# Two 16-head attentions: scores contracted over 32 rows in four row groups, V kept in the array in 32-column groups while the probabilities stream

## The chip, the core and the metric

One core of one Trainium2 chip runs the whole network in one launch. Five engines work side by side: TensorE (PE in the profile, its weight loads PEld), VectorE (DVE), ScalarE (ACT), GpSimd (POOL) and SyncE (SP), which here only issues DMAs. They meet through semaphores. The metric is the device time of the launch in microseconds (us); lower is better. Three executions of the kernel before give a median of 1485.47 us.

## What is computed

Sixty-four sequences of 64 tokens with 128 channels pass six blocks, each with a residual and a layer norm ahead of it: a cross attention with two heads, a one-head self attention, an expert feed-forward, **a cross attention with 16 heads on a context of 128 tokens, a self attention with 16 heads on 65 keys (a global token and the 64 tokens)**, and a mixture of eight experts. The change concerns the two bold blocks (stages 4 and 5 below):

```python
Q = (query @ Wq + bq).reshape(B, N1, 16, 8).transpose(0, 2, 1, 3)
K, V = ...                                   # likewise, from the context (stage 4) or from xg (stage 5)
att = softmax(einsum('bhqd,bhkd->bhqk', Q, K) * SCALE, axis=-1)
out = einsum('bhqk,bhkd->bhqd', att, V)
x = x + out.transpose(0, 2, 1, 3).reshape(B, N1, 128) @ Wo + bo
```

In stage 5 the mask lets the first 63 queries see the 64 keys of block 0 and the last query all 65, since the global token shifts the keys by one. All arithmetic here is fp32, apart from the small bf16 mask product.

## The kernel before

**Units and slots.** A unit is one sequence in one of the two blocks: 64 units in stage 4, 64 in stage 5, in one software pipeline that runs through both (`run_slots`). Each engine has a function for one slot `c` (`pe_slot`, `dve_slot`, `act_slot`, `pool_slot`); in slot `c` unit `c` gets its scores, unit `c-1` its exponentials and transposes, unit `c-2` its product with V, unit `c-3` the transpose of its output. Two units are a pair (one tile of 128 tokens), which is normalised, projected and written back together; `b = c % 2` says which of the two slots of a pair this is. The order on each engine is the order written in its function, and the waits are written out by hand.

**One unit.** Eight head pairs `h` (`HP = 8`) of 2 x 8 channels.

- GpSimd spreads the queries: `big` gets, for each of 16 heads, all 64 queries with every channel outside the head set to 0 (L483, 128 x 1024 elements).
- TensorE makes the scores (L1271): eight products, each with 128 masked queries (2 heads x 64) as the weights and the keys `kT4` streaming, contracted over all 128 channels. They fill the two banks of `wide[b]`; the other unit has the other two banks. In stage 5 two products of one row (L1268, bf16) put the mask there first.
- VectorE takes the row maxima (L941) and subtracts them (L944, two instructions), ScalarE takes the exponentials (L617).
- TensorE transposes the eight 128 x keys blocks (L1301) into two banks, ScalarE copies them to `probsT` (L634, two halves).
- TensorE multiplies by V (L1307): eight products, each with 128 columns of `probsT` as the weights and 17 columns of `vaug` streaming, 16 channels and a column of ones, so that column 16 is the softmax denominator. Transposes of unit `c-1` and products of unit `c-2` alternate in the instruction stream.
- VectorE takes the reciprocals of the 128 x 8 denominators (L954) and multiplies (L958, two instructions of 64 x 64) into `on4`.
- TensorE transposes `on4` (L1288), ScalarE copies it to `oT4` and adds the bias of V (L624, L627), and TensorE projects a pair with `wo4` or `wo5` (L1324, two products). ScalarE copies the result to `ysb` (L648), GpSimd adds it to the tile (L477).

A pair also has its normalisation (L731), its transpose (L1318), the projections of Q and K (L1335, L1336 or L1338, L1339) and of V (L1352), their copies (L609 to L613, L599), and its statistics (L965). An fp32 product is two instructions in the trace, a transpose one.

The PSUM buffers before are eight banks: `wide[0]` and `wide[1]` (scores, two banks each), `T_ps` (transposes, two banks), `A_ps` (all projections and turned tiles) and `O_ps` (products with V).

Of the kernel before, what the change touches and what calls it, by code (L numbers as in the profile page):

```python
# [13 lines left out]
P = 128  # L14
# [16 lines left out]
E = 8  # L31
# [20 lines left out]
def perceiver_kernel(nc, x, ctx, ctxT, mask, cols, rows, br, iota8, ident, headmask, sel2, qneg, e64, esel,  # L52
                     w_kv0, w_qkv0, w_o0, w_qkv1, w_r2, w_down2, w_up2, b_up2,
                     w_q4, w_k4, w_v4, w_o4, w_qkv5, w_o5, w_r6, w_gate6, w_up6, w_down6, b_down6, out):
    with ExitStack() as stack:
# [12 lines left out]
        wide = [stack.enter_context(nc.psum_tensor(f"wide{s}", [P, 2, 512], F32)) for s in range(2)]  # L68
# [30 lines left out]
        hm_sb = sb("hm_sb", [P, 2 * HP])  # L99
        sel2_sb = sb("sel2_sb", [2, P], BF16)  # L100
        qneg_sb = sb("qneg_sb", [1, P], BF16)
        e64_sb = sb("e64_sb", [1, 4 * (S + 1)], BF16)
# [16 lines left out]
        wo5 = sb("wo5", [P, 2, C])  # L119
# [10 lines left out]
        def pairs(name, shape, dt=F32):  # L130
# [29 lines left out]
                 (hm_sb[:, :], headmask), (qneg_sb[:, :], qneg), (e64_sb[:, :], e64), (esel_sb[:, :], esel),  # L160
                 (wdown2[:, :], w_down2), (wup2[:, :, :], w_up2),
                 (bup2[:, :], b_up2), (wq4[:, :], w_q4), (wk4[:, :], w_k4), (wv4[:, :], w_v4), (wo4[:, :, :], w_o4),
                 (wqkv5[:, :], w_qkv5), (wo5[:, :, :], w_o5), (wr6[:, :], w_r6), (wgu6[:, 0:E * FC * P].rearrange("p (a b) -> p a b", b=P), w_gate6),
# [3 lines left out]
        LATER = 16 * len(later)  # L167

# [45 lines left out]
        vaug = pairs("vaug", [P, 2, HP, 17])  # L214
        on4 = pairs("on4", [P, P])
        oT4 = pairs("oT4", [P, 2, P])
        ysb = pairs("ysb", [P, C])
        S_ps = wide
        T_ps = bank[0]
        A_ps, O_ps = bank[1]  # L220
        mst = pairs("mst", [2, M], BF16)
# [67 lines left out]
        def live(c):  # L289
            return 0 <= c < UNITS  # L290
# [71 lines left out]
        def _(sp):  # L362
# [25 lines left out]
        def _(pool):  # L388
            nc.gpsimd.memset(neg_half[:, :], -0.5).then_inc(consts, 1)
            pool.wait_ge(consts, 1)  # L390
# [73 lines left out]
            for s in range(2):  # L464

                nc.gpsimd.memset(vaug[s][:, :, :, 16:17], 1.0).then_inc(d_ones, 1)
                nc.gpsimd.memset(on4[s][:, HP * HD:P], 0.0).then_inc(d_ones, 1)  # L467

            def pool_slot(t, c, k):
# [37 lines left out]
        def _(act):  # L507
# [83 lines left out]
            act.wait_ge(d_ones, 4)  # L591
            def act_slot(t, c, k):
                u, b, here = 4 * t + c, c % 2, 2 * t + c // 2
                par = (c // 2 + 1) % 2
                if b == 0 and live_pair(c // 2):

                    keys = KEYS[which(k, c)]
                    act.wait_ge(d_vp, here + 1)
                    nc.scalar.activation(vaug[1 - par][0:keys, :, :, 0:16],  # L599
                                         A_ps[0:keys, 0:2 * P].rearrange("p (b h d) -> p b h d", b=2, d=16),  # L600
                                         ID).then_inc(d_v, 1)
# [16 lines left out]
                if live(c - 3):  # L618
                    act.wait_ge(d_oT, u - 2)
                    dst = oT4[(c - 3) // 2 % 2]  # L620
                    if which(k, c - 3) == 0:

                        for h in range(2):
                            ins = nc.scalar.activation(dst[:, h, (1 - b) * S:(2 - b) * S], A_ps[:, 384 + h * S:384 + (h + 1) * S],  # L624
                                                       ID, bias=col(BV4H + h))
                    else:
                        ins = nc.scalar.activation(dst[:, :, (1 - b) * S:(2 - b) * S],  # L627
                                                       A_ps[:, 384:512].rearrange("p (h q) -> p h q", h=2), ID)
                    ins.then_inc(d_oTs, 1)
# [885 lines left out]
```

## Time and profile before

| what | us |
|---|---|
| three executions | 1481.9, 1485.47, 1485.57 |
| median | 1485.47 |
| profiled execution: span from the first to the last instruction | 1482.7 |
| PE busy / PE weight loads busy in the span | 1392.3 / 1220.0 |
| DVE / ACT / POOL busy in the span | 863.3 / 675.3 / 477.1 |
| mean granted TensorE clock (1.0 is full) | 0.956 |

The profiled execution has no other time than its span; what lies around the span (the launch, the end) is the difference to the executions, some 3 us to the median. The 128 slots of stages 4 and 5 lie between 451 and 1140 us. Busy time of PE is modelled from pipelined instructions and says little of how full the array is; what an instruction costs is read from the start of it to the start of the next.

### The profile page before, as it was taken

What the parts mean: (1) busy time and instruction counts of PE and PEld (TensorE: products, weight loads), DVE (VectorE), ACT (ScalarE), POOL (GpSimd) and SP (SyncE); (2) the same over time, 40 slices, a digit from 0 to 9 for tenths busy, and PEclk for the clock granted to TensorE, in tenths of its full rate; (3) what the DMA queues carried; (4) which work ended last, traced back from release to release, by engine and by line L of the source; (5) the groups of instructions that cost most, each with busy time, mean ns of one, the idle gap of its engine ahead of it and who ended that gap; (6) DMA issues with size and microseconds to landing.
All of it is one profiled execution on the core that took longest, in us unless ns stands there. A gap on an engine that the chain in (4) does not pass through costs nothing.

```text
span 1482.7 us, 30705 instructions
## 1 busy us (share of the span) xinstructions
PE 1392.3 (94%) x10851; PEld 1220.0 (82%) x10851; DVE 863.3 (58%) x2353; ACT 675.3 (46%) x1531; POOL 477.1 (32%) x426
## 2 busy tenths in 40 slices
PE   2799999786999999999999999999998799999998
PEld 1577777564669999999999999999997688888887
DVE  6677776586435666666674444444444555555555
ACT  1355555243215666666665444444443233333332
POOL 3655555410024445444463534444350000000000
PEclk9899999796999999999999999999996699999999
DMA  8000000000000000000000000000000000000000
GB/s 287 1 1 0 0 0 1 1 1 0 1 0 11 10 11 8 11 11 8 11 4 2 1 0 0 0 0 0 0 1 1 1 8 7 7 7 7 7 0 15
DMA packets 9148, 16.32 MB, mean 11 GB/s; under 512 B 1873, under 2 KB 6402, under 8 KB 8716
## 3 DMA queue, kind: packets, MB, share of 16 engines
q1 hardware_dynamic: 9100, 15.69, 3.1%
q8 instruction: 30, 0.49, 0.1%
q14 instruction: 18, 0.15, 0.0%
HBM read 13.58 MB, written 2.10 MB: 11 GB/s over the span
## 4 chain that ended last, share of the span: by engine, by line
PE 86%; DVE 9%; issue 1%; POOL 1%; ACT 1%; DMA 0%; DVEq 0%; SPq 0%; ACTq 0%; POOLq 0%
PE wide L1271 16%; PE bank L1301 10%; PE bank L1307 9%; PE wide L1403 8%; PE bank L1394 4%; PE bank L1396 4%; PE bank L1395 4%; PE bank L1324 2%; PE wide L1249 2%; PE bank L1140 2%; PE bank L1352 2%; PE bank L1142 2%; PE wide L1152 2%; DVE big L788 1%; PE wide L1268 1%
## 5 line engine op out<-in xcount | busy, mean ns | idle before, releaser
L483 POOL TENSOR_TENSOR big<-xT,hm_sb 128x1024 f32<-128x1024 f32 x128 | 240.7, 1902 | 331.0 <-ACT xT L609 155.4
L1307 PEld LDWEIGHTS bank<-vaug,probsT 128*128 128x128 f32 (+1 forms) x2048 | 299.4, 200 | 0.0
L1307 PE MATMUL bank<-vaug,probsT 128*128 128x17 f32 (+1 forms) x2048 | 295.8, 225 | 0.0
L1301 PE MATMUL bank<-id_sb,probs 128*128 128x128 f32 (+1 forms) x1024 | 288.9, 299 | 0.6 <-ACT probs L617 0.5
L941 DVE TENSOR_REDUCE sm<-wide 128x8 f32<-128x1024 f32 (+1 forms) x128 | 123.2, 962 | 224.0 <-PE wide L1271 223.9
L1271 PE MATMUL wide<-kT,big 128*128 128x128 f32 (+1 forms) x2048 | 252.9, 277 | 0.0
L1271 PEld LDWEIGHTS wide<-kT,big 128*128 128x128 f32 x2048 | 238.8, 192 | 13.7 <-issue 13.7
L634 ACT ACTIVATE probsT<-bank 128x512 f32<-128x512 f32 (+1 forms) x256 | 152.2, 595 | 149.9 <-PE bank L1301 149.9
L1301 PEld LDWEIGHTS bank<-id_sb,probs 128*128 128x128 f32 (+1 forms) x1024 | 176.6, 173 | 6.2 <-issue 5.5
L672 ACT ACTIVATE probs<-bank,cols_sb 128x512 f32<-128x512 f32 x128 | 87.9, 687 | 199.5 <-PE bank L1396 199.5
L1035 DVE SCALAR_TENSOR_TENSOR probs<-bank,cols_sb,probs 128x512 f32<-128x512 f32 x128 | 96.1, 751 | 140.9 <-ACT probs L672 140.9
L1403 PEld LDWEIGHTS wide<-wdown,probs 128*128 128x128 f32 x1024 | 135.3, 193 | 11.5 <-DVE probs L1035 0.9
L1403 PE MATMUL wide<-wdown,probs 128*128 128x128 f32 x1024 | 136.2, 276 | 0.7 <-DVE probs L1035 0.7
L944 DVE TENSOR_TENSOR probs<-wide,sm 128x512 f32<-128x512 f32 (+1 forms) x256 | 131.5, 555 | 4.4
L1394 PE MATMUL bank<-feat_hi,w_hi 128*128 (+1 forms) x256 | 112.6, 440 | 0.3 <-DVE rl_all L995 0.3
L617 ACT ACTIVATE probs<-probs 128x1024 f32<-128x1024 f32 (+1 forms) x128 | 108.2, 846 | 0.5 <-DVE probs L944 0.4
L1396 PE MATMUL bank<-feat_hi,w_lo 128*128 (+1 forms) x256 | 101.5, 397 | 0.0
L1395 PE MATMUL bank<-feat_lo,w_hi 128*128 (+1 forms) x256 | 101.1, 395 | 0.0
L731 DVE TENSOR_SCALAR xn<-x_sb,mean,rstd 128x128 f32 (+1 forms) x192 | 73.4, 416 | 3.9 <-POOL on L467 2.1
L1041 DVE SCALAR_TENSOR_TENSOR x_sb<-wide,route,x_sb 128x128 f32 (+1 forms) x256 | 71.5, 343 | 1.3 <-PE wide L1403 1.3
L424 POOL TENSOR_TENSOR sm<-sm,neg_half 128x8 f32<-128x8 f32 x32 | 52.6, 1643 | 47.4 <-DVE sm L758 47.4
L395 POOL TENSOR_TENSOR rstd<-st_v,neg_half 128x8 f32<-128x8 f32 (+1 forms) x14 | 36.3, 2591 | 97.7 <-DVE st_v L705 97.7
(222 smaller groups left out, 2290.3 us busy)
## 6 DMA issues: line engine op xcount, KB each, us to landing
ctx_sb<-in_ctx SPq DMA_DIRECT2D x4, 768.0 KB, 9.0
ctxT_s<-in_ctxT SPq DMA_DIRECT2D x32, 96.0 KB, 1.9
x_sb<-in_x SPq DMA_DIRECT2D x4, 512.0 KB, 7.3
out<-x_sb SPq DMA_DIRECT2D x8, 256.0 KB, 2.0
wgu<-in_w_gate SPq DMA_DIRECT2D x1, 1024.0 KB
wgu<-in_w_up SPq DMA_DIRECT2D x1, 1024.0 KB
wdown<-in_w_down SPq DMA_DIRECT2D x1, 1024.0 KB
wqkv<-in_w_qkv SPq DMA_DIRECT2D x3, 192.0 KB
```

The costliest lines, as they stand in the source:

```text
L483: nc.gpsimd.tensor_tensor(big[par][:, b, :, :], xT[par][:, 256 + b * S:256 + (b + 1) * S].unsqueeze(1).to_broadcast([P, 2 * HP, S]), sprea ...
L617: nc.scalar.activation(probs[1 - b][:, :, 0:keys], probs[1 - b][:, :, 0:keys], EXP).then_inc(d_exp, 1)
L634: nc.scalar.activation(probsT[1 - b][0:keys, 4 * half:4 * half + 4, :], T_ps[half][0:keys, :].rearrange("p (h q) -> p h q", q=P), ID).then ...
L941: v.tensor_reduce(sm[b][:, 0:HP].rearrange("p (c h) -> p c h", c=2), sc, AX_X, MAX).then_inc(d_nmx, 1)
L944: ins = v.tensor_tensor(probs[b][:, 4 * h:4 * h + 4, 0:keys], sc[:, h, :, :], spread(sm[b][:, 4 * h:4 * h + 4], keys), SUB)
L1271: ins = mm(S_ps[b][:, h // 4, h % 4 * keys:(h % 4 + 1) * keys], big[c // 2 % 2][:, b, 2 * h:2 * h + 2, :], kT4[c // 2 % 2][:, b * keys:(b ...
L1301: ins = nc.tensor.transpose(T_ps[h // 4][0:keys, h % 4 * P:(h % 4 + 1) * P], probs[1 - b][:, h, 0:keys], ident_ap)
L1307: ins = mm(O_ps[:, h * 17:(h + 1) * 17], probsT[b][0:keys, h, :], vaug[(c - 2) // 2 % 2][0:keys, b, h, :], start=True, stop=True)
L1394: mm(bank[k % 2][i][:, :], w_hi[:, chunk], hi, start=True, stop=False)
L1395: mm(bank[k % 2][i][:, :], w_hi[:, chunk], lo, start=False, stop=False)
L1396: ins = mm(bank[k % 2][i][:, :], w_lo[:, chunk], hi, start=False, stop=True)
L1403: ins = mm(wide[0][:, e % 2, j * C:(j + 1) * C], hf[k % 2][:, j * P:(j + 1) * P], wdown6[:, k, :], start=(f == 0 and j == 0), stop=(f == F ...
```

## The change

- **Scores.** Queries and keys of each group of four heads lie in 32 rows. The scores are eight products of 32 rows (two for each row group `g`, four groups), each with 128 masked queries as the weights, into `quad`, four banks, one for each row group. There is one such buffer; the scores of the next unit wait for the subtraction of this one (`d_sub`). GpSimd's masked queries shrink to four heads' patterns, 128 x 256 elements. In stage 5 four products of two columns (bf16, 32 rows) set the mask.
- **Product with V.** 32 columns of V (four heads) are the weights of a column group, and 2 x 128 columns of `probsT` stream; four such products give `O_ps[:, 0:256]`, turned already, with rows and head blocks that belong together and others that don't. Four more with 32 columns of ones give the denominators in `O_ps[:, 256:512]`, spread over all rows.
- **After it.** VectorE takes 128 x 256 reciprocals and multiplies 128 x 256 elements in one instruction. The transpose of `on4` and ScalarE's `oT4` copies are gone. The output projection is four products for a pair, with weights `wom4`, `wom5` that are 0 where rows and blocks don't belong together.
- **Order.** The product with V follows all the transposes of its slot; the output projection moves ahead of them.
- **Setting up.** 36 more small DMAs write `wom4`, `wom5` and the mask rows, after GpSimd has cleared them; before stage 4, TensorE and VectorE fold the bias of V through `wo4` into the bias row.

```diff
-        wide = [stack.enter_context(nc.psum_tensor(f"wide{s}", [P, 2, 512], F32)) for s in range(2)]
+        quad = stack.enter_context(nc.psum_tensor("quad", [P, 4, 512], F32))
+        wide = [quad[:, 2 * s:2 * s + 2, :] for s in range(2)]
...
+        spread_rows = [(wom[h * HD:(h + 1) * HD, h % 4, :], src[h // 2 * HD:(h // 2 + 1) * HD, h % 2, :])
+                       for wom, src in ((wom4, w_o4), (wom5, w_o5)) for h in range(2 * HP)]
+        spread_rows += [(qneg_sb[32 * g:32 * g + 1, :], qneg) for g in range(4)]
...
 # gpsimd, pool_slot
                     nc.gpsimd.tensor_tensor(
-                        big[par][:, b, :, :],
-                        xT[par][:, 256 + b * S:256 + (b + 1) * S].unsqueeze(1).to_broadcast([P, 2 * HP, S]),
+                        qm[par][:, b, :, :],
+                        xT[par][:, 256 + b * S:256 + (b + 1) * S].unsqueeze(1).to_broadcast([P, 4, S]),
                         spread(hm_sb[:, :], S), ALU.mult).then_inc(d_qm, 1)
...
 # scalar, act_slot
-                    nc.scalar.activation(vaug[1 - par][0:keys, :, :, 0:16],
-                                         A_ps[0:keys, 0:2 * P].rearrange("p (b h d) -> p b h d", b=2, d=16),
+                    nc.scalar.activation(v4[1 - par][0:keys, :, :],
+                                         A_ps[0:keys, 0:2 * P].rearrange("p (b v) -> p b v", b=2),
                                          ID).then_inc(d_v, 1)
-                if live(c - 3):
-                    act.wait_ge(d_oT, u - 2)
...
 # vector, dve_slot
-                    sc = S_ps[b][:, :, 0:4 * keys].rearrange("p c (h k) -> p c h k", h=4)
+                    sc = quad[:, :, 0:2 * keys].rearrange("p g (h k) -> p g h k", h=2)
...
-                    v.reciprocal(sm[b][:, 16:16 + HP], ov[:, :, 16]).then_inc(d_rden, 1)
+                    v.reciprocal(rd4[:, :], O_ps[:, 4 * S:8 * S]).then_inc(d_rden, 1)
                     dve.wait_ge(d_rden, u - 1)
-                    for h in range(2):
-                        half = slice(h * S, (h + 1) * S)
-                        ins = v.tensor_tensor(on4[b][half, 0:HP * HD].rearrange("p (h d) -> p h d", d=HD),
...
+                    if live(c - 6):
+                        dve.wait_ge(d_y, (c - 6) // 2 + 2 * t + 1)
+                    v.tensor_tensor(on4[(c - 2) // 2 % 2][:, :, b * S:(b + 1) * S],
+                                    O_ps[:, 0:4 * S].rearrange("p (j q) -> p j q", q=S),
+                                    rd4[:, :].rearrange("p (j q) -> p j q", q=S), MUL).then_inc(d_on, 1)
...
 # tensor, pe_slot
+                    if live(c - 1):
+                        pe.wait_ge(d_sub, u)
+                    if at == 1:
+                        for g in range(4):
+                            rows = slice(32 * g, 32 * (g + 1))
+                            mm(quad[:, g, 0:2 * keys].rearrange("p (h k) -> p h k", k=keys)[:, :, S],
+                               qneg_sb[rows, :], ones_b[rows, :], start=True, stop=False, skip_group_check=True)
+                    for i in range(2):
+                        for g in range(4):
+                            rows = slice(32 * g, 32 * (g + 1))
+                            ins = mm(quad[:, g, i * keys:(i + 1) * keys], qm[c // 2 % 2][rows, b, 2 * i:2 * i + 2, :],
+                                     kT4[c // 2 % 2][rows, b * keys:(b + 1) * keys],
+                                     start=(at == 0), stop=True, skip_group_check=(at == 1))
...
+                    for j in range(4):
+                        ins = mm(A_ps[:, 256:256 + C], on4[(c - 5) // 2 % 2][:, j, :], wom[:, j, :],
+                                 start=(j == 0), stop=(j == 3))
+                    ins.then_inc(d_y, 1)
...
                 if live(c - 2):
+                    keys = KEYS[which(k, c - 2)]
                     pe.wait_ge(d_pTs, 2 * u - 2)
                     pe.wait_ge(d_v, here)
                     if live(c - 3):
                         pe.wait_ge(d_on, u - 2)
...
+                    for g in range(4):
+                        mm(O_ps[32 * g:32 * (g + 1), 0:4 * S], v4[(c - 2) // 2 % 2][0:keys, b, 32 * g:32 * (g + 1)],
+                           probsT[b][0:keys, 2 * g:2 * g + 2, :], start=True, stop=True)
+                    for g in range(4):
+                        ins = mm(O_ps[32 * g:32 * (g + 1), 4 * S:8 * S], ones_f[0:keys, :],
+                                 probsT[b][0:keys, 2 * g:2 * g + 2, :], start=True, stop=True)
+                    ins.then_inc(d_o, 1)
```

## Rows read from the trace of the kernel before

**Rows 1.** One line's instructions, L941: all slots, then stage 5 alone (785 to 1140 us)

```profile
L941 DVE TENSOR_REDUCE sm<-wide x128: 699/962/1226, 453.4 to 1119.5; 128x8 f32<-128x1024 f32 x64, 128x8 f32<-128x520 f32 x64
...
L941 DVE TENSOR_REDUCE sm<-wide x63: 699/700/700, 785.4 to 1119.5; 128x8 f32<-128x520 f32 x63
```

**Rows 2.** Busy us of each engine in stretches, then granted clock, DMA share, GB/s

```profile
500.00:600.00 100.00, 100.00 (x922) 97.77 (x921) 65.04 (x134) 66.85 (x146) 43.86 (x38) 1.00 0.03 10
...
291.20:292.30 1.10, 1.10 (x18) 0.98 (x17) 0.00 (x0) 0.98 (x2) 0.00 (x0) 0.50 0.03 7
```

**Rows 3.** PE in order of time, stage 4: start, length, what, count

```profile
602.59 1.95 PE L1271 MATMUL wide<-kT,big 128*128 128x128 f32 x16
604.38 0.27 PE L1288 MATMUL bank<-id_sb,on 128*128 128x128 f32 x1
...
607.15 0.38 PE L1335 MATMUL bank<-ctxT_s,wk 96*128 96x256 f32 x1
607.36 0.27 PE L1336 MATMUL bank<-xT,wq 128*128 128x128 f32 x1
```

**Rows 4.** Costliest groups: busy us, mean ns of one, idle before

```profile
L483 POOL TENSOR_TENSOR big<-xT,hm_sb 128x1024 f32<-128x1024 f32 x128 | 240.7, 1902 | 331.0 <-ACT xT L609 155.4
...
L1307 PE MATMUL bank<-vaug,probsT 128*128 128x17 f32 (+1 forms) x2048 | 295.8, 225 | 0.0
```

**Rows 5.** PE in order of time, stage 0: products in row and column groups

```profile
203.99 0.47 PE L1117 MATMUL wide<-probs,xT 64*64 64x128 f32 x8
204.26 0.31 PE L1119 MATMUL wide<-probs,xT 64*64 64x64 f32 x8
204.66 0.66 PE L1128 MATMUL bank<-id_sb,big 128*128 128x128 f32 x4
205.24 0.33 PE L1140 MATMUL bank<-probsT,feat_T 128*64 128x64 f32 x2
205.50 0.33 PE L1142 MATMUL bank<-probsT,feat_T 64*64 64x64 f32 x2
```

**Rows 6.** PE in order of time, stage 1: products in two column groups

```profile
281.82 0.69 PE L1193 MATMUL bank<-probs 128*64 128x64 f32 x16
...
291.21 1.12 PE L1193 MATMUL bank<-probs 128*64 128x64 f32 x16
```

**Rows 7.** DVE in order of time, a slot of stage 4

```profile
599.25 1.23 DVE L941 TENSOR_REDUCE sm<-wide 128x8 f32<-128x1024 f32 x1 [1.83 <-PE wide L1271]
600.51 1.29 DVE L944 TENSOR_TENSOR probs<-wide,sm 128x512 f32<-128x512 f32 x2
601.71 0.34 DVE L731 TENSOR_SCALAR xn<-x_sb,mean,rstd 128x128 f32 x1
602.25 0.21 DVE L954 RECIPROCAL sm<-bank 128x8 f32<-128x8 f32 x1 [0.20 <-PE bank L1307]
602.50 0.46 DVE L958 TENSOR_TENSOR on<-bank,sm 64x64 f32<-64x64 f32 x2
602.98 0.29 DVE L965 BATCH_NORM_STATS2 stats<-x_sb  x1
```

**Rows 8.** DVE in order of time, a slot of stage 5

```profile
904.16 0.70 DVE L941 TENSOR_REDUCE sm<-wide 128x8 f32<-128x520 f32 x1 [2.09 <-PE wide L1271]
904.90 0.77 DVE L944 TENSOR_TENSOR probs<-wide,sm 128x260 f32<-128x260 f32 x2
905.58 0.63 DVE L731 TENSOR_SCALAR xn<-x_sb,mean,rstd 128x128 f32 x1
```

**Rows 9.** DVE's reciprocals by shape: busy us, mean ns of one

```profile
L770 DVE RECIPROCAL sm<-sm 128x2 f32<-128x2 f32 x32 | 5.1, 160 | 2.3 <-ACT probs L526 2.3
...
L846 DVE RECIPROCAL sm<-sm 128x4 f32<-128x4 f32 x8 | 1.4, 178 | 0.3
...
L1021 DVE RECIPROCAL st_b<-st_a 128x32 f32<-128x32 f32 x1 | 0.4, 353 | 0.0
```

**Rows 10.** ACT in order of time, stage 5: V's copy, then the exponentials

```profile
907.47 0.38 ACT L599 ACTIVATE vaug<-bank 65x256 f32<-65x256 f32 x1
907.75 0.63 ACT L617 ACTIVATE probs<-probs 128x520 f32<-128x520 f32 x1
```

More of the change, by code:

```diff
@@ L118, in perceiver_kernel @@
         wqkv5 = sb("wqkv5", [P, 3 * C])
-        wo5 = sb("wo5", [P, 2, C])
+        wom4 = sb("wom4", [P, 4, C])
+        wom5 = sb("wom5", [P, 4, C])
         wr6 = sb("wr6", [P, E])
@@ L213, in perceiver_kernel @@
         kT4 = pairs("kT4", [P, 2 * M])
-        vaug = pairs("vaug", [P, 2, HP, 17])
-        on4 = pairs("on4", [P, P])
-        oT4 = pairs("oT4", [P, 2, P])
+        v4 = pairs("v4", [P, 2, C])
+        rd4 = sb("rd4", [P, 4 * S])
+        on4 = pairs("on4", [P, 4, P])
         ysb = pairs("ysb", [P, C])
-        S_ps = wide
         T_ps = bank[0]
         A_ps, O_ps = bank[1]
+        qm = [bigf[s][:, 0:8 * S].rearrange("p (b j q) -> p b j q", b=2, j=4) for s in range(2)]
         mst = pairs("mst", [2, M], BF16)
@@ L370, in _ @@
                 sp.dma_start(dst, src).then_inc(loaded_later, 16)
+            sp.wait_ge(cleared, 3)
+            for dst, src in spread_rows:
+                sp.dma_start(dst, src).then_inc(rows_spread, 16)
             for s in range(2):
@@ L463, in _ @@
             power_last(2)
-            for s in range(2):
-                nc.gpsimd.memset(vaug[s][:, :, :, 16:17], 1.0).then_inc(d_ones, 1)
-                nc.gpsimd.memset(on4[s][:, HP * HD:P], 0.0).then_inc(d_ones, 1)
+            pool.wait_ge(d_bias, 1)
             def pool_slot(t, c, k):
@@ L590, in _ @@
             act.wait_ge(d_gtok, 2)
-            act.wait_ge(d_ones, 4)
             def act_slot(t, c, k):
@@ L1251, in _ @@
                     ins.then_inc(c_y, 1)
+            pe.wait_ge(consts, 3)
+            pe.wait_ge(rows_spread, SPREAD_ROWS)
+            pe.wait_ge(c_upd, GROUPS)
+            for h in range(2):
+                ins = mm(bank[0][0][:, 0:C], cols_sb[:, BV4H + h:BV4H + h + 1].to_broadcast([P, P]), wo4[:, h, :],
+                         start=(h == 0), stop=(h == 1))
+            ins.then_inc(d_vbias, 1)
             def pe_slot(t, c, k):
@@ L1262, in pe_slot @@
                     pe.wait_ge(d_qk, 2 * here + 2)
-                    if live(c - 2):
-                        pe.wait_ge(d_sub, u - 1)
-                    if at == 1:
-                        for h in range(2):
-                            mm(S_ps[b][:, h, 0:4 * keys], qneg_sb[:, :], e64_sb[:, :], start=True, stop=False,
-                               skip_group_check=True)
-                    for h in range(HP):
-                        ins = mm(S_ps[b][:, h // 4, h % 4 * keys:(h % 4 + 1) * keys],
-                                 big[c // 2 % 2][:, b, 2 * h:2 * h + 2, :],
-                                 kT4[c // 2 % 2][:, b * keys:(b + 1) * keys],
-                                 start=(at == 0), stop=True, skip_group_check=(at == 1))
@@ new lines, in pe_slot @@
+                    ins.then_inc(d_scores, 1)
+                if b == 0 and live_pair(c // 2 + 1):
+                    pe.wait_ge(d_normed, here + 2)
+                    if live_pair(c // 2):
+                        pe.wait_ge(d_v, here + 1)
+                    nc.tensor.transpose(A_ps[:, 0:P], xn[0][:, 0, :], ident_ap).then_inc(d_turned, 1)
+                if b == 1 and live(c - 5):
+                    wom = (wom4, wom5)[which(k, c - 5)]
+                    pe.wait_ge(d_on, u - 3)
+                    if live_pair(c // 2 + 1):
+                        pe.wait_ge(d_qk, 2 * here + 4)
+                    else:
+                        pe.wait_ge(d_ys, (c - 7) // 2 + 2 * t + 1)
+                    for j in range(4):
+                        ins = mm(A_ps[:, 256:256 + C], on4[(c - 5) // 2 % 2][:, j, :], wom[:, j, :],
+                                 start=(j == 0), stop=(j == 3))
+                    ins.then_inc(d_y, 1)
@@ new lines, in pe_slot @@
+                if live(c - 1):
+                    keys = KEYS[which(k, c - 1)]
+                    pe.wait_ge(d_exp, u)
+                    if live(c - 2):
+                        pe.wait_ge(d_pTs, 2 * u - 2)
+                    for h in range(HP):
+                        ins = nc.tensor.transpose(T_ps[h // 4][0:keys, h % 4 * P:(h % 4 + 1) * P],
+                                                  probs[1 - b][:, h, 0:keys], ident_ap)
+                        if h % 4 == 3:
+                            ins.then_inc(d_pT, 1)
```

87 lines of the change are left out of this document (19 added, 68 removed).

## The prediction

> **What bounds the kernel now.** I read the 16-head stages from the outside in: first how long a slot is, then which engine fills it, then what one instruction of that engine costs, and last what the next engine would need if the first were quick. The maxima L941, one for each slot, start at 453.4 (slot 0), 785.4 (slot 65) and 1119.5 us (slot 127) [rows 1]: 332.0 / 65 = 5.11 us a slot in stage 4, and 334.1 / 62 = 5.39 in stage 5. So a pair of slots takes 10.22 and 10.78. In 100 us of stage 4 TensorE is busy for all 100 and its weight loads for 97.8, at full clock, VectorE for 65 [rows 2]. The reader is to see that TensorE never waits here, and that the third that VectorE has over is all the room there is before it becomes the next bound.
>
> What TensorE pays for is weight loads. The sixteen instructions of the scores follow each other every 0.112 us (602.59 to 604.38) [rows 3], 128 columns of weights for 128 columns of keys. The product with V streams only 17 columns and still fills 296 us of the span, because its weights are 128 columns as well [rows 4]. Where the stream is the longer part, an fp32 instruction of 256 columns takes 0.21 (607.15 to 607.36) [rows 3].
>
> **Part 1: TensorE's slot after the change.** Does the array work on several small tiles at once, in fp32? Two other stages show it. L1117 and L1119 are four tiles of 64 x 64, each with two instructions of 128 and two of 64 columns. In series that would be 8 x 0.112 + 8 x 0.06 = 1.38 us; from first start to last end it is 0.58 [rows 5]. L1193 has two column groups; its sixteen instructions of 64 columns lie within 0.69, last latency included, so a group's eight take about 0.06 each, as if the other were not there [rows 6]. Four column groups of 32 columns are not in the trace. I take full overlap, and keep the series as the other end (below).
>
> A change of tile shape is dear: L1140 and L1142 differ in their rows, and two instructions of 64 columns then take 0.26 (205.24 to 205.50) [rows 5] in place of 0.12. That is 0.14 a change, and a slot after has four (into and out of row groups, into and out of column groups): 0.56.
>
> - Scores: four row groups, in each four instructions of 0.112, 0.45, and 0.03 to start them.
> - Product with V and denominators: four column groups, in each four instructions of 256 columns at 0.21: 0.84, and 0.03.
> - Transposes: four of L1128 take 0.58 with one change of shape behind them [rows 5], so 0.11 each; eight are 0.88.
> - For an even slot the turned tile (0.11) and the projections of Q and K (0.65 in stage 4, 0.45 in stage 5); for an odd one the output projection, now eight instructions (0.90), and V (0.45), all at the prices of [rows 3].
> - Stage 5's mask, four tiny products: near 0 if they overlap as the tiles above do, 0.4 at the most (two of 260 columns, as now, at 0.21); I take 0.10.
>
> Common part 0.56 + 0.48 + 0.87 + 0.88 = 2.79. A pair is 3.55 + 4.14 = 7.69 in stage 4 and 3.45 + 4.24 = 7.69 in stage 5. Even slots of stage 5 wait as well: V's copy and the exponentials behind it take 0.91 on ScalarE (907.47 to 908.38) [rows 10], with some 0.3 for V's product to end and for two semaphores; TensorE is at the transposes after 0.97, so it waits about 0.3. TensorE could do a pair in 8.0.
>
> **Part 2: VectorE's slot after the change.** This decides. In place of 8 reciprocals for each row there are 256. One instruction takes 0.160 us for 2, 0.178 for 4, 0.353 for 32 elements [rows 9]: from 4 to 32 that is 6.25 ns an element, far above the 1.2 ns of a maximum (1.23 us for 1024) [rows 7]. At 256 it gives 0.353 + 224 x 0.00625 = 1.75 us, and 0.04 to the multiplication behind it. Bounds: 0.34 if it ran at the rate of an ordinary pass (a subtraction of 260 elements, two in 0.68) [rows 8], and 2.37 with the steepest two rows (9 ns, from 2 to 4). I take 1.75, since the widest interval carries it.
>
> The Trainium skill, "VectorE: DVE Perf Modes", section on the eight-slice pipeline, says that a reciprocal is an iterated divide with a repeat count of 8; at its 0.96 GHz that is an estimate of 8.3 ns an element. By it the instruction would take 2.22 us and the sum below would end near 1432. The rows of this case say three quarters of that.
>
> The multiplication is one pass of 256 elements, 0.34, where two took 0.48 (602.50 to 602.98). Maximum and subtractions stay: 1.26 + 1.20 in stage 4 [rows 7], 0.74 + 0.68 in stage 5 [rows 8]. Odd slots add normalisation and statistics, 0.45 in stage 4, and 0.65 in stage 5, where L731 takes 0.34 to 0.63. So stage 4: 1.26 + 1.20 + 1.79 + 0.34 = 4.59 and 5.04, **9.63 a pair**; stage 5: 0.74 + 0.68 + 1.79 + 0.34 = 3.55 and 4.20, 7.75 a pair.
>
> **Part 3: the waits.** With one score buffer, scores `c` wait for `d_sub` of `c-1`, and behind them on TensorE wait the turned tile, the output projection, the transposes and the product with V. But when VectorE has subtracted `c-1` it goes on to normalise and to the 2.13 us of reciprocal and multiplication for `c-3`; the scores need some 0.9 until they can be read. So VectorE finds them ready, and the single buffer costs nothing while the reciprocal is there; without it VectorE would wait the 0.9, less its other work. The product with V into the one `O_ps` waits for that multiplication too (0.34 + 1.79 behind the subtraction, TensorE arriving at about 2.0), and has the maximum and the subtraction, 1.42 or more, to finish in 1.0. `d_y` in front of the multiplication is from a slot earlier.
>
> Off the path: GpSimd's 1.90 us [rows 4] shrinks with a quarter of the elements to between 0.48 and 1.90, at most what it was; ScalarE loses the `oT4` copies. Both had room. The 36 DMAs are queued behind the loads on SP, more than 400 us ahead of their use; the `ctxT_s` loads behind them are for the same stage. Folding the bias and clearing cost nothing before 440 us, and up to 1 us there: I take 1.
>
> **The sum.** Stage 4 is VectorE's: 32 pairs x (10.22 - 9.63) = -19. Stage 5 is TensorE's by a little, 8.0: 31.5 pairs x (10.78 - 8.0) = -88. With the 1 us, -106. The profiled span of 1482.7 becomes 1377; with the 3 us that lie between it and the median of 1485.5, **1380 us**. Within it, a reciprocal 0.15 us off either way moves stage 4 by 10 and stage 5 by some 2, shape changes at double price add 18 to stage 5 and free ones take 8 (there VectorE's 7.75 holds): with both, 1360 to 1410, and I start at 1355 for waits that come out shorter.
>
> **The rivals.**
> - *The reciprocal runs at a pass's rate.* VectorE's pair falls to 6.7 and 4.9, TensorE bounds both stages: 7.69 and some 0.5 of waits, as the exponentials of stage 4 are longer: 8.2. Then -65 - 88 + 1: 1334. Against it stand the three rows, on one line.
> - *The reciprocal is steeper (9 ns), or only two column groups run at a time.* The first adds 0.62 a slot: pairs of 10.87 and 8.99, +21 - 56 + 1: 1451. The second adds 4 x 0.21 = 0.84 on TensorE, pairs of 9.7: -17 - 34 + 1: 1436. For it speaks that rows 6 show two groups and no more; against, that rows 5 show four tiles.
> - *Slower: the column groups don't overlap at all*, so that part of the change doesn't do what it says. Then sixteen instructions of 256 columns in series take 3.36 in place of 0.84, TensorE's pair is 13.0, and +89 + 70 + 1 give 1645. It decides from the point where the pair passes 10.5, that is with 1.25 us more a slot, six of the sixteen beyond the four in series. Rows 6 speak against it.
> - *Slower by the clock.* TensorE now has gaps of about 1 us a slot in stage 4. At the granted clock of 0.50 [rows 2] the sixteen instructions of L1193 took 1.12, not 0.69 [rows 6], 1.62 times as long; a pair of 12.8 would give about 1630. The same point decides. Against it: TensorE would still be busy for 3.85 of 4.8 us there, and in stage 5 nearly always.
>
> **How the numbers follow.** Forecast (1355 to 1410) 0.60; quick reciprocal 0.10; steep reciprocal or two groups (1410 to 1460) 0.18; the two slower cases 0.10 together; no gain, from waits that add up, 0.02. The range 1330 to 1450 takes in both ends of the reciprocal and leaves out the slower cases and a rest of the third. A measurement tells 0.3%, some 4.5 us, from no change. Faster 0.87, same 0.02, slower 0.11.
>
> **What the profile after would show.** The reciprocal: about 1.75 us each, and VectorE above 95% busy in stage 4 with TensorE waiting there. Sixteen score instructions within 0.5 us of starts, sixteen with V within 0.9. Slots of 4.8 in stage 4 and 4.0 in stage 5. Granted clock 1.00 in both. The forecast is wrong if the reciprocal is not near 1.75, if products of neighbouring column groups start 0.2 apart, or if VectorE has gaps ahead of its maxima in stage 4, since then the one buffer costs what I put at nothing.

## The result, and the profile after

The kernel after takes **1373.43 us** (median of four executions, 1371.8 to 1374.68) beside 1483.9 for the kernel before on the same chip: ratio 0.9255, 95% interval 0.9242 to 0.9268. The prediction was 1380. The profiled execution took 1373.81 us with a span of 1372.0, where before had 1482.7.

The one line of the maxima again, all slots and then stage 5 alone, as in [rows 1]:

```profile
L943 DVE TENSOR_REDUCE sm<-quad x128: 678/953/1225, 450.1 to 1013.7; 128x8 f32<-128x1024 f32 x64, 128x8 f32<-128x520 f32 x64
...
L943 DVE TENSOR_REDUCE sm<-quad x63: 678/689/700, 763.3 to 1013.7; 128x8 f32<-128x520 f32 x63
```

Slots 0, 65 and 127 start at 450.1, 763.3 and 1013.7. So stage 4 has 313.2 / 65 = 4.82 us a slot and stage 5 250.4 / 62 = 4.04, in pairs **9.64 and 8.08** where the prediction had 9.63 and 8.0. By the same three starts the 110.7 us of the span part like this: stage 4 18.8 (332.0 to 313.2), stage 5 83.7 (334.1 to 250.4), before the first maximum 3.3, behind the last one 4.9.

Busy time of the engines in 100 us of stage 4 and of stage 5 (columns as in [rows 2]), and the costliest groups:

```profile
500.00:600.00 100.00, 85.42 (x995) 61.02 (x993) 97.33 (x123) 57.03 (x114) 20.71 (x40) 1.00 0.04 10
800.00:900.00 100.00, 97.58 (x1319) 71.16 (x1318) 94.34 (x152) 54.64 (x138) 26.03 (x50) 1.00 0.00 0
```

```profile
L954 DVE RECIPROCAL rd<-bank 128x256 f32<-128x256 f32 x128 | 224.2, 1752 | 11.6 <-PE bank L1324 11.5
...
L496 POOL TENSOR_TENSOR big<-xT,hm_sb 128x256 f32<-128x256 f32 x128 | 75.7, 613 | 230.5 <-ACT xT L621 112.8
L943 DVE TENSOR_REDUCE sm<-quad 128x8 f32<-128x1024 f32 (+1 forms) x128 | 121.8, 951 | 7.4 <-PE quad L1282 6.7
```

The bound of stage 4 has moved from TensorE (100 of 100 us in [rows 2], now 85) to VectorE (65, now 97). Stage 5 sits between the two. The new cost is L954: one reciprocal is 1.752 us. The last row answers a question of the prediction: VectorE, which had long idle times ahead of its maxima ([rows 7, 8] show 1.83 and 2.09 in single slots), now waits for scores only 6.7 us in the whole span, although there is one score buffer.

TensorE in order of time in a slot of stage 4, then VectorE around the same slot:

```profile
507.51 0.73 PE L1282 MATMUL quad<-kT,big 32*128 32x128 f32 x16 [0.72 <-DVE probs L946]
...
508.17 1.16 PE L1301 MATMUL bank<-wom,on 128*128 128x128 f32 x8
...
509.16 1.04 PE L1310 MATMUL bank<-id_sb,probs 128*128 128x128 f32 x8
...
510.13 0.64 PE L1321 MATMUL bank<-probsT,v 128*32 128x256 f32 x8
...
510.58 0.61 PE L1324 MATMUL bank<-probsT,ones_f 128*32 128x256 f32 x8
...
511.13 0.71 PE L1350 MATMUL bank<-wv,ctxT_s 96*128 96x128 f32 x4
```

```profile
506.08 1.29 DVE L946 TENSOR_TENSOR probs<-quad,sm 128x512 f32<-128x512 f32 x2
...
507.28 1.75 DVE L954 RECIPROCAL rd<-bank 128x256 f32<-128x256 f32 x1
...
509.15 0.42 DVE L959 TENSOR_TENSOR on<-bank,rd 128x256 f32<-128x256 f32 x1
...
509.49 1.22 DVE L943 TENSOR_REDUCE sm<-quad 128x8 f32<-128x1024 f32 x1
```

Read starts, since the length of a group includes the latency of its last instruction. The scores have 0.66 us to the next line, where sixteen instructions took 1.79 in [rows 3]. V and the ones together have 1.00 (510.13 to 511.13), sixteen instructions of 256 columns: four column groups run at once. TensorE waits 0.72 us ahead of the scores for the subtractions of the unit before (L946): VectorE comes to the maximum and the subtractions of a slot only when the reciprocal and the multiplication ahead of them are through, as at 509.49.

### The profile page after: what moved, and what is told of

It reads as the page before. It is cut to its first block, busy times and chain, and to the rows that moved or that the text cites. A ratio compares the mean times of both kernels' runs of the same rounds, so it can differ in the third digit from the quotient of the medians.

```text
span 1372.0 us, 30836 instructions
## 1 busy us (share of the span) xinstructions
PE 1224.4 (89%) x11111; PEld 939.9 (69%) x11111; DVE 1028.9 (75%) x2226; ACT 605.6 (44%) x1339; POOL 313.3 (23%) x427
## 4 chain that ended last, share of the span: by engine, by line
PE 59%; DVE 29%; issue 5%; ACT 2%; POOL 2%; DVEq 1%; DMA 0%; ACTq 0%; SPq 0%; POOLq 0%
DVE rd L954 8%; PE quad L1401 8%; DVE sm L943 6%; PE bank L1392 4%; PE bank L1394 4%; PE bank L1310 4%; PE bank L1393 4%; DVE probs L946 4%; PE bank L1301 3%; PE bank L1321 3%; PE quad L1249 3%; PE bank L1140 2%; PE bank L1142 2%; PE quad L1152 2%; PE bank L1324 2%
## 5 line engine op out<-in xcount | busy, mean ns | idle before, releaser
L954 DVE RECIPROCAL rd<-bank 128x256 f32<-128x256 f32 x128 | 224.2, 1752 | 11.6 <-PE bank L1324 11.5
L1310 PE MATMUL bank<-id_sb,probs 128*128 128x128 f32 (+1 forms) x1024 | 136.8, 277 | 14.7 <-ACT probs L629 13.8
L1401 PEld LDWEIGHTS quad<-wdown,probs 128*128 128x128 f32 x1024 | 134.2, 191 | 11.6 <-DVE probs L1035 0.9
L1401 PE MATMUL quad<-wdown,probs 128*128 128x128 f32 x1024 | 135.0, 275 | 0.7 <-DVE probs L1035 0.7
L946 DVE TENSOR_TENSOR probs<-quad,sm 128x512 f32<-128x512 f32 (+1 forms) x256 | 131.4, 555 | 4.4
L496 POOL TENSOR_TENSOR big<-xT,hm_sb 128x256 f32<-128x256 f32 x128 | 75.7, 613 | 230.5 <-ACT xT L621 112.8
L943 DVE TENSOR_REDUCE sm<-quad 128x8 f32<-128x1024 f32 (+1 forms) x128 | 121.8, 951 | 7.4 <-PE quad L1282 6.7
L1282 PE MATMUL quad<-kT,big 32*128 32x128 f32 (+1 forms) x2048 | 87.9, 286 | 35.6 <-DVE probs L946 32.9
L629 ACT ACTIVATE probs<-probs 128x1024 f32<-128x1024 f32 (+1 forms) x128 | 108.3, 846 | 4.5 <-DVE probs L946 3.5
L1321 PE MATMUL bank<-probsT,v 128*32 128x256 f32 (+1 forms) x1024 | 81.8, 390 | 5.0 <-DVE on L959 2.4
L1324 PE MATMUL bank<-probsT,ones_f 128*32 128x256 f32 (+1 forms) x1024 | 79.2, 379 | 0.0
```

The costliest lines, as they stand in the source:

```text
L943: v.tensor_reduce(sm[b][:, 0:HP].rearrange("p (g h) -> p g h", g=4), sc, AX_X, MAX).then_inc(d_nmx, 1)
L946: ins = v.tensor_tensor(probs[b][:, h::2, 0:keys], sc[:, :, h, :], spread(sm[b][:, h:HP:2], keys), SUB)
L954: v.reciprocal(rd4[:, :], O_ps[:, 4 * S:8 * S]).then_inc(d_rden, 1)
L1282: ins = mm(quad[:, g, i * keys:(i + 1) * keys], qm[c // 2 % 2][rows, b, 2 * i:2 * i + 2, :], kT4[c // 2 % 2][rows, b * keys:(b + 1) * keys ...
L1310: ins = nc.tensor.transpose(T_ps[h // 4][0:keys, h % 4 * P:(h % 4 + 1) * P], probs[1 - b][:, h, 0:keys], ident_ap)
L1321: mm(O_ps[32 * g:32 * (g + 1), 0:4 * S], v4[(c - 2) // 2 % 2][0:keys, b, 32 * g:32 * (g + 1)], probsT[b][0:keys, 2 * g:2 * g + 2, :], star ...
```

## Experiments

All edits are to the kernel after, if nothing else is said. Pairs are worked out from the starts of the maxima as above (slots 0, 65, 127), in the profiled execution.

| run | us | ratio to before, 95% | maxima start at | pair, stage 4 / 5 |
|---|---|---|---|---|
| before | 1483.9 | 1 | 453.4, 785.4, 1119.5 | 10.22 / 10.78 |
| after | 1373.43 | 0.9255 (0.9242 to 0.9268) | 450.1, 763.3, 1013.7 | 9.64 / 8.08 |
| recip_twice | 1595.58 | 1.0742 (1.0723 to 1.0761) | 455.2, 870.7, 1246.2 | 12.78 / 12.11 |
| recip_8 | 1340.63 | 0.9026 (0.901 to 0.9042) | 449.2, 738.6, 984.8 | 8.90 / 7.94 |
| recip64 | 1345.19 | 0.9065 (0.9034 to 0.9095) | 449.9, 740.3, 987.9 | 8.94 / 7.99 |
| exp_first | 1370.1 | 0.9218 (0.9192 to 0.9244) | 449.1, 766.6, 1009.6 | 9.77 / 7.84 |
| recip64_exp_first | 1302.89 | 0.8774 (0.8751 to 0.8797) | 448.0, 710.6, 944.1 | 8.08 / 7.53 |
| v_only | 1449.58 | 0.9766 (0.9741 to 0.9791) | 450.3, 775.6, 1089.1 | 10.01 / 10.11 |
| scores_only | 1725.68 | 1.1588 (1.1541 to 1.1636) | 450.4, 906.6, 1357.3 | 14.04 / 14.54 |
| scores_fill128 | 1564.62 | 1.0542 (1.0511 to 1.0573) | 449.1, 838.7, 1196.7 | 11.99 / 11.55 |
| scores_fill32 | 2246.95 | 1.5139 (1.5094 to 1.5184) | 449.2, 1176.3, 1869.3 | 22.37 / 22.35 |

### The reciprocal, twice and nearly gone

```diff
+v.reciprocal(rd4b[:, :], O_ps[:, 4 * S:8 * S])                                   # recip_twice
 v.reciprocal(rd4[:, :], O_ps[:, 4 * S:8 * S]).then_inc(d_rden, 1)
```

> A second reciprocal of the same 256 elements into a buffer that nobody reads, ahead of the real one. VectorE theory: every slot of stage 4 grows by the whole 1.75 us (64 x 1.75 = 112), and of stage 5 by nearly the whole, since TensorE's 8.0 a pair is only 0.2 above VectorE's: 63 x 1.6 = 101; together 1580 to 1595 us. Rival (the reciprocal lies partly beside waits, and the slots have slack): less than 1520 us.

```diff
-v.reciprocal(rd4[:, :], O_ps[:, 4 * S:8 * S]).then_inc(d_rden, 1)                # recip_8
+v.reciprocal(rd4[:, 0:8], O_ps[:, 4 * S:4 * S + 8]).then_inc(d_rden, 1)
```

> Leaves out 248 of the 256 reciprocals of each row (rd4 holds ones there), everything else as in the changed kernel. VectorE theory (the 1.75 us reciprocal bounds stage 4 and nearly stage 5): VectorE's pair of slots falls from 9.7 to 6.7 us in stage 4 and from 7.8 to 4.9 in stage 5, TensorE takes over with 8.0 to 8.3 a pair; stage 4 gains 32 x 1.4 to 1.7, stage 5 at most 5 us: 1315 to 1330 us. Rival (the single score buffer is what holds the slots, so that TensorE waits for the subtraction whatever VectorE does next): pairs stay within 0.3 us, 1360 to 1373 us. Second rival: stage 5 is VectorE's as well and gains as much as stage 4: below 1300 us.

A second reciprocal adds 222.2 us to the time, 1595.58 beside a range of 1580 to 1595. (Its profiled execution was 18 us above the median of its runs, so the pairs in the table are a little long.) The second of the two reciprocals, and busy times of all of stage 4, then of all of stage 5:

```profile
L956 DVE RECIPROCAL rd<-bank 128x256 f32<-128x256 f32 x128 | 217.0, 1695 | 0.0
```

```profile
455.00:871.00 416.00, 300.78 (x3125) 215.98 (x3125) 406.16 (x454) 183.31 (x357) 70.69 (x129) 0.91 0.02 7
871.00:1246.00 375.00, 332.45 (x3244) 244.25 (x3244) 333.99 (x449) 137.39 (x335) 68.32 (x123) 0.73 0.00 0
```

In stage 4 VectorE is busy for 406 of 416 us and a slot grows by 1.57 us, nearly all of the 1.70 that a second reciprocal takes: there VectorE sets the pace. In stage 5 a slot grows by 2.02, more than a reciprocal, so that something else is in it. The granted clock is 0.73 in the mean, where the kernel after has 0.99. By the starts of the maxima, all pairs but one take 10.8 to 11.1 us where the clock is 0.84 or more in the mean, and 12.2 to 14.0 where it is below 0.75. So some 34 us of this profiled execution (31 pairs, 12.11 beside 11.0, an estimate) are the clock's. The other executions have a mean clock of 0.885 to 0.891, the kernel after 0.951 to 0.958. That the sum came out near the range is therefore in part luck.

With 248 of the 256 reciprocals left out, the time falls by only 33 us, 24 of them in stage 4, whose pair goes to 8.90 and not to the 8.0 to 8.3 that TensorE's own work allows. Of the two ranges for recip_8 neither was met: the time lies between them. Stage 5 stays near where it was, at 7.94, so there TensorE holds it, as predicted. What holds 8.90? The chain of what released what, one pair of stage 4 of recip_8 (start, length, what):

```profile
509.54 1.06 ACT probs L629
510.72 1.09 PE bank L1311 x8
...
512.38 0.43 PE bank L1325 x8
512.81 0.63 PE bank L1336 x2
513.44 0.24 PE bank L1337 x2
513.97 0.48 ACT kT L622
514.49 1.16 PE bank L1302 x8
515.64 0.95 PE bank L1311 x8
...
517.60 0.66 PE bank L1351 x4
518.56 1.06 ACT probs L629
```

VectorE isn't in it. Twice a pair TensorE stands still for ScalarE: in the odd slot 0.17 us for the copies of q and k behind the projections (L1336, L1337, then L622), in the even one 0.58 for the exponentials L629, which stand on ScalarE behind the copy of V that waits for L1351. VectorE does wait for scores now, 0.43 and 0.74 us in the two slots, but off this chain. New theory: the order written out for ScalarE, copies ahead of the exp, is the next bound. Rival: the one score buffer.

### A narrow reciprocal, and the exp first

recip64 computes the whole block. The ones are masked to the 8 rows of each head (`om`), so that the four products of a column group add up to one denominator for each row and query, and 64 columns of reciprocals do for all four heads:

```diff
-for g in range(4):
-    ins = mm(O_ps[32 * g:32 * (g + 1), 4 * S:8 * S], ones_f[0:keys, :],
-             probsT[b][0:keys, 2 * g:2 * g + 2, :], start=True, stop=True)
+for j in range(4):
+    for g in range(4):
+        ins = mm(O_ps[32 * g:32 * (g + 1), 4 * S:5 * S], om[0:keys, 32 * j:32 * (j + 1)],
+                 probsT[b][0:keys, 2 * g + j // 2, (j % 2) * S:(j % 2 + 1) * S],
+                 start=(j == 0), stop=(j == 3))
...
-v.reciprocal(rd4[:, :], O_ps[:, 4 * S:8 * S]).then_inc(d_rden, 1)
+v.reciprocal(rd4[:, 0:S], O_ps[:, 4 * S:5 * S]).then_inc(d_rden, 1)
...
-                rd4[:, :].rearrange("p (j q) -> p j q", q=S), MUL).then_inc(d_on, 1)
+                rd4[:, 0:S].unsqueeze(1).to_broadcast([P, 4, S]), MUL).then_inc(d_on, 1)
```

> The kernel after, with the denominators in 64 columns: the ones are masked to 8 columns for each head, four products of 64 columns add up in each column group, and the reciprocal runs over 128x64 in place of 128x256. The whole computation is there. If the reciprocal's width is what sets stage 4 in the kernel after (1752 ns at 256 elements, 353 at 32 in stage 0, so about 550 at 64), VectorE's pair falls from 9.63 to about 7.2 us, and the time is that of the run that left 248 of 256 reciprocals out (1340.6, pairs 9.0 and 8.0): 1336 to 1348. Rival: the ones' products, 16 in place of 4 at the same 1024 columns, cost TensorE a start each, 0.3 us a slot or more, and stage 5, which TensorE bounds, pays it: 1355 to 1375.

exp_first moves two blocks: on ScalarE the exponentials ahead of the copies of V, q and k, on TensorE the eight transposes of the probabilities ahead of the turn of x and of the output projection.

```diff
 def act_slot(t, c, k):
...
+    if live(c - 1):
+        act.wait_ge(d_sub, u)
+        ... EXP ... .then_inc(d_exp, 1)
     if b == 0 and live_pair(c // 2):      # copy of V
...
     if b == 1 and live_pair(c // 2 + 1):  # copies of q and k
...
-    if live(c - 1):
-        act.wait_ge(d_sub, u)
-        ... EXP ... .then_inc(d_exp, 1)
```

> The kernel after, with ScalarE's exp ahead of the copies of V, q and k in its slot, and TensorE's transposes of probs ahead of the turn of x and of the output projection. VectorE bounds stage 4 here (its pair is 9.73 us, 97% busy), so nothing is due there; in stage 5 the even slots lose their wait for the exp, 0.1 to 0.3 us a pair: 1362 to 1374. Rival: the new order puts the copies behind the exp and the projections behind them, so a wait comes back at the scores, and stage 5 is slower: above 1378.

> Both edits together. Where the reciprocal was left out, a pair of stage 4 took 9.0 us although VectorE was 75% and TensorE 92% busy; its chain went through the projections, ScalarE's copies of q and k (0.85 us) and only then the exp (1.06 us), which is queued behind the copies. If that queue is what stood between 9.0 and TensorE's own 8.2 to 8.3 us, exp first gives it back: 32 pairs by 0.7 us in stage 4 and up to 0.3 in stage 5, 1308 to 1322. Rival: the single score buffer sets the 9.0 (scores wait for the subtractions, and the subtractions for the scores), and the order of ScalarE changes nothing: 1335 to 1348.

Each edit alone did what its theory said: recip64 lands at 1345.19, within 5 us of the run that nearly left the reciprocals out, and exp_first at 1370.1, a gain that is not clear of noise, with 7.4 us won in stage 5 (a pair of 7.84 in place of 8.08) and 4.3 lost in stage 4 (9.77 in place of 9.64). Busy times of exp_first in two stretches of stage 4:

```profile
560.00:660.00 100.00, 83.45 (x998) 61.08 (x995) 97.39 (x123) 58.17 (x112) 21.64 (x42) 1.00 0.03 11
670.00:740.00 70.00, 59.48 (x636) 44.81 (x635) 65.33 (x89) 37.49 (x73) 17.75 (x27) 0.90 0.03 9
```

The loss lies where the clock fell, and at full clock the order costs stage 4 nothing: by the starts of the maxima, most pairs take 9.72 and 9.83 us as in the kernel after. Those that take longer than there are the first, where the granted clock is 0.77 in the mean, and four between 671 and 744 us, where it falls to 0.50 for a part of each.

Both edits together give more than their sum: 1302.89, below its range of 1308 to 1322. Alone they save 28.2 and 3.3 us, together 70.5. In stage 4 VectorE covered ScalarE's order, and ScalarE's order covered what a faster VectorE could give. The reciprocals (between 500 and 600 us) and busy times of recip64_exp_first:

```profile
L957 DVE RECIPROCAL rd<-bank 128x64 f32<-128x64 f32 x25 | 13.8, 553 | 4.9 <-PE bank L1328 4.9
```

```profile
500.00:600.00 100.00, 97.85 (x1794) 80.38 (x1797) 90.19 (x149) 68.51 (x136) 25.78 (x51) 1.00 0.04 12
...
800.00:900.00 100.00, 100.00 (x2023) 83.63 (x2023) 71.16 (x160) 59.98 (x147) 28.32 (x54) 1.00 0.00 0
```

TensorE is busy for 98 and 100 us of 100, and the one score buffer is still there: the rival is out for stage 4, where 2 us in 100 are all that it could still cost. This is the fastest version here, with the whole computation in it, 5.1% below the kernel after (1302.89 / 1373.43).

### Half the change at a time

v_only is the kernel after with the scores over 128 rows again (eight products of one head pair each, into the same one buffer, with the 1024 elements of GpSimd's spread):

```diff
-for i in range(2):
-    for g in range(4):
-        ... mm(quad[:, g, i * keys:(i + 1) * keys], qm[c // 2 % 2][rows, b, 2 * i:2 * i + 2, :],
-               kT4[c // 2 % 2][rows, b * keys:(b + 1) * keys], ...)
+for h in range(HP):
+    ... mm(quad[:, h // 2, h % 2 * keys:(h % 2 + 1) * keys], big[c // 2 % 2][:, b, 2 * h:2 * h + 2, :],
+           kT4[c // 2 % 2][:, b * keys:(b + 1) * keys], ...)
```

> Undoes the row groups alone: scores contract 128 rows again with GpSimd's 16 patterns, in the same four banks, with the single buffer; the product with V stays as changed. Theory (row groups save TensorE 1.79 - 0.76 = 1.0 us a slot, and that is the gain of stage 5): TensorE's pair rises from 7.7 to 9.8 in stage 4, about level with VectorE's 9.7, and to 10.0 or 10.3 in stage 5 where the mask keeps its row groups; 1373 + 3 to 10 + 31.5 x 2.1 to 2.4 = 1440 to 1460 us. Rival (the column groups give most of the gain): below 1405 us.

1449.58, within its range: the half of the change that concerns V is worth 35 us by itself. Without the row groups a slot of stage 5 is 1.0 us longer (10.11 for 8.08 a pair), as its theory said, and both VectorE and TensorE are full in stage 4:

```profile
500.00:600.00 100.00, 100.00 (x976) 83.43 (x976) 97.36 (x121) 55.35 (x111) 46.52 (x40) 1.00 0.03 10
```

scores_only is the kernel before with the other half: the row-group scores, their mask, and the one four-bank buffer (V, `on4` and the output as before).

> The other half alone: the kernel before with the row-group scores, the four-bank single buffer and the small masks; the product with V, its 8 reciprocals and the transposes of the output as before. Theory (the product with V in column groups saves TensorE nothing, 2.17 + 0.45 a slot against 2.45 + 0.23, and costs VectorE 1.75): TensorE's pair is 10.22 - 2.06 = 8.2 in stage 4 and 10.78 - 2.3 = 8.5 in stage 5, VectorE has room: 1485 - 65 - 72 = 1345 to 1360 us, so faster than the whole change. Rival A (the single score buffer binds once the reciprocal doesn't hide it: scores, maximum, subtraction and exponentials in a row, then transposes): pairs above 9.0, over 1385 us. Rival B (both halves are needed for the gain): over 1420 us.

The theory missed by far: 1725.68, **slower than before by 16%**. The number lies in the range of rival B, which named no mechanism. The trace says where the time goes. Busy times of four stretches:

```profile
500.00:530.00 30.00, 25.60 (x283) 22.82 (x283) 20.25 (x43) 19.61 (x46) 6.30 (x12) 1.00 0.04 11
530.00:560.00 30.00, 27.38 (x232) 24.39 (x232) 16.68 (x34) 16.93 (x38) 5.38 (x10) 0.76 0.02 7
600.00:700.00 100.00, 98.29 (x594) 88.61 (x593) 42.81 (x89) 42.36 (x93) 12.57 (x24) 0.50 0.02 6
1000.00:1100.00 100.00, 100.00 (x712) 94.43 (x711) 33.14 (x97) 36.66 (x90) 14.20 (x27) 0.50 0.00 0
```

Between 530 and 560 us the granted clock goes from 1.00 to 0.50 (2.4 to 1.2 GHz) and stays there through both stages, with TensorE 98 to 100% busy in the rows above. By its busy share alone this kernel doesn't differ from the kernel after: ahead of the fall TensorE was 85% busy, as much as in stage 4 of the kernel after, where the clock stays at 1.00. And at full clock it was hardly faster than before either: by the starts of the maxima a pair takes 10.13 us there (before 10.22, the theory 8.2), and 15.89 once the clock is 0.50. TensorE waits for ScalarE again (PE in order of time, at full clock):

```profile
471.23 0.73 PE L1284 MATMUL quad<-kT,big 32*128 32x128 f32 x16
472.22 0.30 PE L1300 MATMUL bank<-id_sb,on 128*128 128x128 f32 x1 [0.26 <-ACT kT L619]
473.16 0.30 PE L1313 MATMUL bank<-id_sb,probs 128*128 128x128 f32 x1 [0.64 <-ACT probs L626]
```

So the expectation failed twice, and the clock is the larger part: in stage 4 it costs 5.8 us a pair, the rest of the miss 1.9.

### What took the clock

In stage 4, where its clock fell, scores_only lacks a block that before, after and v_only have in every slot: fp32 products over all 128 rows, other than transposes, with 128 or more columns streaming (the scores of before, the product with V of after). Two fills, added to scores_only, have the same count, columns and place, eight products a slot ahead of the wait for the exp, and differ in their rows, 128 or 32. Their results are overwritten unread.

```diff
 if live(c - 1) and live(c - 2):
+    for _ in range(8):
+        mm(T_ps[1][:, 384:512], wqkv5[0:128, 0:P], wqkv5[0:128, P:2 * P], start=True, stop=True)   # scores_fill128
+        mm(T_ps[1][:, 384:512], wqkv5[0:32, 0:P], wqkv5[0:32, P:2 * P], start=True, stop=True)     # scores_fill32
```

> The run with the row-group scores alone, with eight more fp32 products a slot whose result is thrown away: 128 rows by 128 columns, moving 128, put ahead of TensorE's wait for the exp. By the 16 instructions in 1.79 us of the scores of before they take 1.8 us a slot, of which 0.6 lies in the wait. Theory: the granted clock fell to half in the run with the row-group scores alone because the products that use all 128 rows had gone; with eight of them back the clock stays near full, pairs are about 12.4 us in both stages and the time is 1570 to 1610. Rival: the clock fell for another reason (that kernel's V products of 17 columns behind a weight load of 128 each, which stay), and falls again: above 1800, mean clock under 0.8.

> The same with eight products of 32 rows in place of 128, in one row group, so of the same number and the same columns (the result is thrown away here too). If what counts is that all 128 rows work, the clock falls to half again and the time is above 1800; if it only counts that TensorE doesn't wait, the clock stays and the time is that of the fill of 128 rows, 1570 to 1610.

The fill of 128 rows in order of time (scores_fill128), and the first fills of 32 rows (scores_fill32):

```profile
602.20 1.95 PE L1308 MATMUL bank<-wqkv 128*128 128x128 f32 x16
603.99 0.27 PE L1316 MATMUL bank<-id_sb,probs 128*128 128x128 f32 x1
```

```profile
456.38 1.95 PE L1308 MATMUL bank<-wqkv 32*128 32x128 f32 x16
...
602.71 3.78 PE L1308 MATMUL bank<-wqkv 32*128 32x128 f32 x16
```

At full clock both take 1.95 us. With 128 rows the added work makes the kernel **faster** by 161 us than scores_only (1564.62 beside 1725.68, and 5 below its range): the clock is 0.955 in the mean and 1.00 in stages 4 and 5 from 460 us on. With 32 rows it falls with the first fills: up to 458 us the two have nearly the same clock (0.74 and 0.71 in the mean from 440 to 460), then one stays at 1.00 and the other at 0.50. Busy times, first of scores_fill128, then of scores_fill32:

```profile
440.00:460.00 20.00, 16.26 (x125) 14.31 (x125) 8.48 (x12) 6.47 (x14) 3.70 (x7) 0.74 0.04 11
...
500.00:600.00 100.00, 98.66 (x1042) 93.32 (x1041) 56.08 (x115) 53.98 (x122) 17.23 (x33) 1.00 0.03 9
```

```profile
440.00:460.00 20.00, 16.18 (x118) 14.23 (x119) 8.48 (x12) 5.95 (x12) 3.72 (x8) 0.71 0.04 11
460.00:480.00 20.00, 20.00 (x114) 18.10 (x113) 6.58 (x13) 6.55 (x14) 1.64 (x3) 0.50 0.02 6
```

Between these two kernels the rows of the fill decide, 128 or 32, and with the rows goes the tile shape; the two were not told apart. From 460 us on TensorE is never short of work in scores_fill32, and the clock stays at 0.50 until the stages end.

Rows alone are not the whole of it. In stage 5 of the kernel after, the product with V has only 65 rows, and the clock is 1.00 there until the last pairs (PE in order of time):

```profile
852.62 0.64 PE L1321 MATMUL bank<-probsT,v 65*32 65x256 f32 x8
```

And recip_twice has the same products as the kernel after, at a slower pace (TensorE busy for 72% of stage 4 in place of 85), and its clock is 0.91 in stage 4 and 0.73 in stage 5. Which of its products keep the clock of the kernel after was not tried.

The Trainium skill, "TensorE: Matmul & The Clock Gate", Part 1 on the HAM clock gate, says that the gate follows how busy the matrix engine has been. recip_twice agrees with that. The two fills don't, if busy is the profile's busy time: by it TensorE is full at 0.50.

## Why the prediction was right

**The bound in stage 4 (Part 2).** The step that carried the forecast was the reciprocal at 1.75 us, read off the rows of 4 and 32 elements [rows 9]. It is 1.752. The run with 64 columns adds 0.553, so from 32 (0.353) to 64 and from 64 to 256 the rate is 6.25 ns an element both times. The rival of the quick reciprocal says that the three rows lie on one line. They don't: from 2 to 4 elements it is 9 ns, so the choice of the wider interval carried the number. VectorE's pair of 9.63 came out as 9.64, 19 us as predicted, and stage 4 of recip_twice shows that this engine sets the pace there. That the two agree to 0.01 is luck: 9.64 is a mean with the shorter pairs at the start of the stage, most pairs take 9.72 or 9.83, and from the reciprocal to the multiplication it is 1.87 (507.28 to 509.15) where the sum had 1.79. The estimate by the Trainium skill, "VectorE: DVE Perf Modes", section on the eight-slice pipeline (2.22 us), was too dear, by a quarter.

**TensorE's slot (Part 1).** Full overlap of the four column groups, for which there was no row, holds: 1.00 us with the change of shape, where the sum had 0.87 + 0.14. Scores 0.66 for 0.48 + 0.14. Output projection 0.99 (508.17 to 509.16) for 0.90, transposes 0.97 with the change of shape (509.16 to 510.13) for 0.88 + 0.14. TensorE's 7.69 a pair is best held against the run in which nothing else is left in the way, recip64_exp_first: 7.53 in stage 5 at 100% busy. The 8.08 of the kernel after is the 8.0 predicted, with the wait of the even slots: moving the exp ahead takes 0.24 of it back.

**The waits (Part 3).** "The single buffer costs nothing while the reciprocal is there" holds: 6.7 us in the span. What would come behind the reciprocal was wrong in its cause. The rival of a quick reciprocal had TensorE at 8.2 and 1334 us; with the reciprocal nearly gone the pair is 8.90 and the time 1340.63, and what TensorE waits for is ScalarE's order in stage 4, not the one buffer. I had seen that order, V's copy ahead of the exponentials [rows 10], for stage 5 alone.

**The slower rival by the clock** had a chance of 0.10 together with the columns in series. It did not come, but my reason against it (TensorE busy for 3.85 of 4.8 us) doesn't hold: scores_only was as busy and fell. Half of the change alone met it, and at 1725.68 it costs more than the 1630 that I gave it. The whole change was nearer to it than I thought: with a second reciprocal in each slot (recip_twice), and TensorE waiting for it, the clock falls in parts of both stages. What keeps the clock in the kernel after was not taken apart further; the runs show that the half with V, added to the scores in row groups, is enough for that.

**Small terms.** GpSimd 0.61, within 0.48 to 1.90. The 1 us for the setup was wrong in sign: the first maximum comes 3.3 us earlier. Behind the last maximum 4.9 us went that I had not counted. Stage 5 gave 83.7 and not 88. Why the start is earlier was not tried.

## What to carry to other kernels

Where an engine is quickened, ask of the next one what its own instruction costs per element, and take the rate from two shapes in the trace: a reciprocal that went from 8 to 256 elements a row left 18.8 us of gain in stage 4, and with 64 elements it is 41.6. Where an edit alone gives nothing, look which other wait covers it before dropping it: 28 and 3 us made 70 together. And put the granted clock of each stretch beside the busy share after any change that thins out TensorE's products or lets it wait longer; a time can meet its range with the clock in it, as that of recip_twice nearly did.

## What was not expected of the hardware

- TensorE at 98 to 100% busy in stretch after stretch, and a granted clock of 0.50 for over 800 us in scores_only, and for 1400 in scores_fill32; sixteen more instructions a slot over 128 rows brought 1.00 back, sixteen over 32 rows did not.
- The same products at a slower pace lost the clock in part: recip_twice has 0.91 in stage 4 and 0.73 in stage 5, where the kernel after has 1.00 and 0.99.
- Sixteen fp32 instructions take the same 1.95 us with 32 and with 128 rows at full clock, so rows that stand still save no time by themselves; four row groups at once do (the scores' 0.66 for 1.79).
- Sixteen products of 64 columns in column groups take TensorE no longer than four of 256: L1328 has 0.45 us in the chain of recip64, L1325 0.43 in that of recip_8.
